# Cross-attention on one core: the output projection of a batch moved one step earlier in the next batch

## The chip, the core and the metric

The kernel runs on one core of one Trainium2 chip. The metric is the time of one execution on the device in microseconds (us), as the median of several runs. Engines are called by the profile's names: PE is TensorE (matrix products), PEld its weight loads, DVE is VectorE, ACT is ScalarE, POOL is GpSimd, SP is SyncE, which here only issues DMAs.

## The reference

For each of 8 batches, 100 query rows of width 128 attend to 1444 context rows of width 128 through 16 heads of 64:

```python
qh = (q @ W_qs).reshape(B, Lq, 16, 64)
kh = (k @ W_ks).reshape(B, k.shape[1], 16, 64)
vh = (v @ W_vs).reshape(B, v.shape[1], 16, 64)
attn = softmax(einsum('bqhd,bkhd->bhqk', qh, kh) / 8)
out = einsum('bhqk,bkhd->bqhd', attn, vh).reshape(B, Lq, 1024)
x = out @ fc_w + fc_b + q
return (x - mean(x)) * rsqrt(var(x) + 1e-5) * ln_g + ln_b
```

Here q is x[8, 100, 128], and k and v are both ctx[8, 1444, 128]; everything is float32.

## The kernel before

**What is computed.** The weights are merged once: A[h] = W_q[h] W_k[h]^T / 8 and M[h] = W_v[h] fc_w[h]. Then the scores of a head are (x A[h]) ctx^T, what a head attends to is softmax(scores) ctx, and the output of a batch is the sum over heads of attended[h] M[h]. Most operands are split into a high and a low fp32r part, and a product is three matmuls (high by high, high by low, low by high). The output projection (`project_out`, L909) and the transposes are plain fp32.

**Tiles and steps.** The 16 x 100 = 1600 query rows of a batch make 13 tiles of up to 128 rows. A batch is 13 steps, t = 0 to 12, one per tile. In step t PE computes the scores of tile t + 1 in three chunks of keys (512, 512, 420; L692 to L694), transposes the exponentials of tile t chunk by chunk into two PSUM banks (L822), and then takes a few of the 12 key slots of the context product (L900 to L904) of the group of tiles before. The groups are tiles 0-2, 3-5, 6-8 and 9-12. The list `PRODUCT_SLOTS` gives the slots of each step: 5 in step 3, 3 in step 4, 4 in step 5. The first tile of a group (0, 3, 6, 9) is not transposed by PE: POOL splits its weights into 16-bit halves (`halve`, L604), SP issues DMA transposes (L499), and POOL joins the halves (`join`, L612). DVE (`high_part`, L1215, at the beginning of step t + 2) and ACT (L1029, at the beginning of step t + 3) round it to the high part, and POOL subtracts (`low_part`, L620).

**What runs beside PE.** For each tile DVE takes three chunk maxima (L1071) and the tile's maximum (L1075), ACT then exponentiates three chunks (L943). For a tile that PE transposed, ACT copies each chunk from its PSUM bank to the high part (L1038) and DVE subtracts the low part (L1203, and L1207 for the last 36 keys). PE may transpose chunk c only when DVE has done the low part of two chunks before, since there are two banks. Scores and side work go through a ring of five PSUM banks in the order in which PE issues them; PE waits until the bank's last content was read.

**Side work.** After the product of a step PE does the step's entries of the table `SIDES`, in the order of its list: "ctxT" (transposes of the next context), "Q" (queries of coming batches), "X" (transposes of x), "M", and "proj", the output projection of the batch before. DVE and ACT read the results: DVE one step later (`step_before`, between the low parts of chunks 1 and 2), ACT at the end of the same step. For "proj" DVE runs `normalise` (L1122 y, L1125 neg_mean, L1127 z, which is written into x_in), ACT at the end of step `PROJ_STEP` + 1 the sum of squares (L1000), and DVE in step `PROJ_STEP` + 2, after the first chunk maximum, `variance` (L1132). The rest of the layer norm is done for batches 0 to 6 together at the end.

**What stands around it.** DVE multiplies each finished product by the reciprocals into `attended` (`attend`, L1111, L1115) at the first step of a group, ahead of everything else of that step; the product of the next group waits for it before its first slot. Group 3 of batch b - 1 is attended in step 3 of batch b, so that `attended` is then whole. In batch 1, step 3 also has the entry ("X", 1): the transposes of x for batches 4 to 7 (L711). After its part of tile 0 of batch 1, POOL waits for these (L671) and adds fc_b to all of x_in (L675), before it goes on to tile 3. Batches 2 and 3 have a "Q" in steps 3 and 5. ACT exponentiates tile 5 only when POOL has halved tile 3 (L1052), since the two share a buffer. Batch 0 has no projection; that of the last batch is done in its own tail.

```python
PROJ_STEP = 4
SIDES = [{t: NEXT_CTX.get(t, []) + ([("proj", 0)] if kind and t == PROJ_STEP else []) for t in range(13)}
         for kind in range(LAST)] + [{PROJ_STEP: [("proj", 0)]}]
for kind, t, e in ((0, 3, ("M", 1)), (0, 3, ("M", 2)), (0, 4, ("M", 3)), (1, 3, ("X", 1))):
    SIDES[kind][t].append(e)
```

Of the kernel before, what the change touches and what calls it, by code (L numbers as in the profile page):

```python
# [42 lines left out]

PRODUCT_SLOTS = [4, 4, 4, 5, 3, 4, 4, 4, 4, 4, 3, 2, 3]

PROJ_STEP = 4

# [12 lines left out]
NEXT_CTX = {6: [("ctxT", 0)], 8: [("ctxT", 1)], 10: [("ctxT", 2)]}  # L62
# [3 lines that stand above are left out]
# [7 lines left out]
def cross_attention(nc, x, ctx, w_q, w_k, w_v, fc_w, fc_b, ln_g, ln_b, out):  # L73
# [140 lines left out]
    with ExitStack() as stack:  # L214
# [722 lines left out]
        def _(act):  # L937
# [60 lines left out]
            def sum_squares(count):  # L998
                act.wait_ge(mean_ready, count)
                act.activation(squared[:, :], y[:, :], ACT.Square, bias=neg_mean[:, 0:1], accum_out=squares[:, :])\  # L1000
                   .then_inc(squares_ready, 1)

            def side(b, t, kind):
                if t == PROJ_STEP + 1 and kind:
                    sum_squares(b)
                for what, n in sides(kind, t):
                    src = bank((what, t, n), kind)
                    if (what, n) in BY_ACT:
                        copy_start((what, n), src)
                    elif what == "Q":  # L1010
                        set_high(src, n)
                    elif what == "X":
                        xT_high(src, n)
                    elif what == "ctxT":
                        ctxT_high(src, b + 1, n)
# [52 lines left out]
        def _(dve):  # L1068
# [61 lines left out]
            def variance(b, count):  # L1130
                dve.wait_ge(squares_ready, count)
                dve.tensor_scalar(var[:, bass.ds(b, 1)], squares[:, :], 1.0 / V, LN_EPS, ALU.mult, ALU.add)\  # L1132
                   .then_inc(var_ready, 1)
# [47 lines left out]
            def body(b, kind):  # L1181
                first, last = kind == 0, kind == LAST
                for t in range(TILES):
# [4 lines left out]
                    def next_maximum(c):  # L1188
                        if last and t == TILES - 1:
                            return  # L1190
                        tile, bb = (0, b + 1) if t == TILES - 1 else (t + 1, b)
                        chunk_maximum(bank(("s", t + 1, c), kind), bb, tile, c)
                        if c == CHUNKS - 1:
                            tile_maximum(bb, tile)
# [40 lines left out]
                    next_maximum(0)  # L1235
                    if t == PROJ_STEP + 2 and not first:
                        variance(b - 1, b)
# [69 lines left out]
```

## Time and profile before

| | |
|---|---|
| median of 3 runs | 616.33 us (615.25 to 622.21) |
| profiled execution, its own time | 616.01 us |
| its span, first to last instruction | 614.0 us |
| mean granted TensorE clock | 0.999 |
| busy: PE, PEld | 591.6 us (96%), 520.3 us (85%) |
| busy: DVE, POOL, ACT | 480.7 us (78%), 410.4 us (67%), 405.6 us (66%) |
| output projections (L911) | 256 matmul records, 29.8 us in all, 7 of 8 within the batches |

A row of the timeline is: start, duration, engine, line, operation, out<-in, shapes, how many; in brackets the engine's idle time before it and what ended it. Matmuls overlap, so the time that one takes from its neighbours is read from start to start. Times are us from the start of the span.

### The profile page before, as it was taken

What the parts mean: (1) busy time and instruction counts of PE and PEld (TensorE: products, weight loads), DVE (VectorE), ACT (ScalarE), POOL (GpSimd) and SP (SyncE); (2) the same over time, 40 slices, a digit from 0 to 9 for tenths busy, and PEclk for the clock granted to TensorE, in tenths of its full rate; (3) what the DMA queues carried; (4) which work ended last, traced back from release to release, by engine and by line L of the source; (5) the groups of instructions that cost most, each with busy time, mean ns of one, the idle gap of its engine ahead of it and who ended that gap; (6) DMA issues with size and microseconds to landing.
All of it is one profiled execution on the core that took longest, in us unless ns stands there. A gap on an engine that the chain in (4) does not pass through costs nothing.

```text
span 614.0 us, 10890 instructions
## 1 busy us (share of the span) xinstructions
PE 591.6 (96%) x3498; PEld 520.3 (85%) x3498; DVE 480.7 (78%) x1044; ACT 405.6 (66%) x1082; POOL 410.4 (67%) x467
## 2 busy tenths in 40 slices
PE   8989998989999999999999999999999999999997
PEld 7778977978889988898978988798888988889886
DVE  4758986758878788787997688887887779886884
ACT  3757775747767577675776577665776667676671
POOL 5185555596768666796658867497667866597670
PEclk9999999999999999999999999999999999999999
DMA  6023576656636645476534434345343453232221
GB/s 195 30 58 103 140 154 147 124 123 159 145 93 142 165 98 140 97 128 168 126 66 98 115 92 92 62 100 130 80 78 71 90 141 84 65 65 44 64 66 45
DMA packets 152266, 64.19 MB, mean 105 GB/s; under 512 B 135494, under 2 KB 149522, under 8 KB 152210
## 3 DMA queue, kind: packets, MB, share of 16 engines
q1 hardware_dynamic: 151922, 62.51, 44.8%
q10 hardware_dynamic: 288, 0.98, 0.4%
q8 instruction: 29, 0.48, 0.4%
q14 instruction: 27, 0.22, 0.2%
HBM read 27.15 MB, written 11.93 MB: 64 GB/s over the span
## 4 chain that ended last, share of the span: by engine, by line
PE 63%; DVE 22%; ACT 6%; DMA 3%; issue 3%; POOL 3%; SPq 0%; POOLq 0%; DVEq 0%; ACTq 0%
PE tbank L822 10%; DVE mx L1071 7%; PE ring L692 7%; PE pv L900 7%; PE pv L902 7%; PE pv L901 7%; PE ring L693 7%; PE ring L694 7%; DVE wt_lo L1203 6%; PE ring L911 4%; ACT weights L943 3%; ACT wt_hi L1038 2%; DMA turned<-joined 1%; DVE wt_hi L1215 1%; DVE attended L1111 1%
## 5 line engine op out<-in xcount | busy, mean ns | idle before, releaser
L1071 DVE TENSOR_REDUCE mx<-ring 128x1 f32<-128x512 f32 (+1 forms) x309 | 191.2, 652 | 70.1 <-PE ring L694 68.9
L943 ACT ACTIVATE weights<-ring,neg_max 128x512 f32<-128x512 f32 (+1 forms) x309 | 200.8, 661 | 58.7 <-DVE neg_max L1075 54.6
L1038 ACT ACTIVATE wt_hi<-tbank 128x512 fp32r<-128x512 f32 (+1 forms) x219 | 126.3, 577 | 124.0 <-PE tbank L822 78.9
L612 POOL COPY joined<-turned 128x768 uint16<-128x768 uint16 x124 | 127.1, 1064 | 59.5 <-DMA turned<-joined 59.1
L1203 DVE TENSOR_TENSOR wt_lo<-tbank,wt_hi 128x512 fp32r<-128x512 f32 (+3 forms) x219 | 131.6, 613 | 26.8 <-ACT wt_hi L1038 26.4
L620 POOL TENSOR_TENSOR wt_lo<-joined,wt_hi 128x384 fp32r<-128x384 f32 x124 | 114.3, 943 | 52.4 <-DVE wt_hi L1215 37.8
L692 PE MATMUL ring<-ctxT_hi,q_hi 128*128 128x512 f32 (+1 forms) x309 | 133.5, 432 | 3.5 <-DVE xT_lo L1087 2.7
L604 POOL COPY joined<-weights 128x768 uint16<-128x768 uint16 x124 | 100.6, 839 | 50.6 <-ACT weights L943 47.3
L822 PEld LDWEIGHTS tbank<-ident,weights 128*128 128x128 f32 (+1 forms) x803 | 94.5, 140 | 42.5 <-issue 18.9
L822 PE MATMUL tbank<-ident,weights 128*128 128x128 f32 (+1 forms) x803 | 124.8, 271 | 5.3 <-DVE wt_lo L1203 4.7
L900 PE MATMUL pv<-wt_hi,ctx_hi 128*128 128x384 f32 (+1 forms) x341 | 124.5, 365 | 5.6 <-DVE attended L1111 4.2
L693 PE MATMUL ring<-ctxT_lo,q_hi 128*128 128x512 f32 (+1 forms) x309 | 117.9, 382 | 0.0
L902 PE MATMUL pv<-wt_lo,ctx_hi 128*128 128x384 f32 (+1 forms) x341 | 117.5, 345 | 0.0
L901 PE MATMUL pv<-wt_hi,ctx_lo 128*128 128x384 f32 (+1 forms) x341 | 117.5, 345 | 0.0
L694 PE MATMUL ring<-ctxT_hi,q_lo 128*128 128x512 f32 (+1 forms) x309 | 117.4, 380 | 0.0
L900 PEld LDWEIGHTS pv<-wt_hi,ctx_hi 128*128 128x128 f32 x341 | 64.1, 188 | 9.9 <-issue 6.8
L692 PEld LDWEIGHTS ring<-ctxT_hi,q_hi 128*128 128x128 f32 x309 | 58.3, 189 | 11.5 <-DVE xT_lo L1087 3.1
L694 PEld LDWEIGHTS ring<-ctxT_hi,q_lo 128*128 128x128 f32 x309 | 58.0, 188 | 9.3
L901 PEld LDWEIGHTS pv<-wt_hi,ctx_lo 128*128 128x128 f32 x341 | 64.3, 189 | 1.1
L902 PEld LDWEIGHTS pv<-wt_lo,ctx_hi 128*128 128x128 f32 x341 | 64.0, 188 | 1.3
L943 ACT ACTIVATION_READ_ACCUMULATOR weights<-ring,neg_max 128x1 f32 x309 | 62.4, 202 | 0.0
L693 PEld LDWEIGHTS ring<-ctxT_lo,q_hi 128*128 128x128 f32 x309 | 58.7, 190 | 2.7
(133 smaller groups left out, 608.2 us busy)
## 6 DMA issues: line engine op xcount, KB each, us to landing
q_hi<-q_store_hi SPq DMA_DIRECT2D x28, 200.0 KB, 2.6
q_lo<-q_store_lo SPq DMA_DIRECT2D x28, 200.0 KB, 2.9
ctx_in<-in_ctx_dram SPq DMA_DIRECT2D x7, 704.0 KB
recip_rows<-recip_line SPq DMA_DIRECT2D x24, 192.0 KB, 3.7
q_store_hi<-stage SPq DMA_DIRECT2D x16, 200.0 KB, 2.6
q_store_lo<-stage SPq DMA_DIRECT2D x16, 200.0 KB, 3.7
q_store_hi<-stage SPq DMA_DIRECT2D x16, 150.0 KB, 2.9
q_store_lo<-stage SPq DMA_DIRECT2D x16, 150.0 KB, 3.5
```

The lines of the kernel that those rows point to most:

```text
L612: pool.tensor_copy(words.rearrange("p (k h) -> p h k", h=2), source[:, :, :].rearrange("p (h s) r -> p h (s r)", h=2)).then_inc(joined_don ...
L692: pe.matmul(o, q_hi[:, lhs], ctxT_hi[:, parity, keys], start=True, stop=False)
L693: pe.matmul(o, q_hi[:, lhs], ctxT_lo[:, parity, keys], start=False, stop=False)
L694: pe.matmul(o, q_lo[:, lhs], ctxT_hi[:, parity, keys], start=False, stop=True).then_inc(scores_ready, 1)
L822: done = pe.transpose(dst[:, i, 0:r], weights[0:r, t % 2, keys_of(s)], ident[0:r, 0:r])
L900: pe.matmul(pv[:, 0:w], ctx_hi[:, s, :], hi, start=(s == 0), stop=False)
L901: pe.matmul(pv[:, 0:w], ctx_lo[:, s, :], hi, start=False, stop=False)
L902: done = pe.matmul(pv[:, 0:w], ctx_hi[:, s, :], lo, start=False, stop=False)
L943: done = act.activation(weights[:, t % 2, START[c]:START[c] + WIDTH[c]], src[:, 0:WIDTH[c]], ACT.Exp, bias=neg_max[:, t:t + 1], accum_out= ...
L1038: act.activation(wt_hi[g % 2][:, CS * c:CS * c + CS, at:at + r], tbank[k % TBANKS][:, :, 0:r], ACT.Copy).then_inc(wt_hi_done, 1)
L1071: dve.tensor_reduce(mx[:, t, c:c + 1], src[:, 0:WIDTH[c]], AX.X, ALU.max).then_inc(chunk_max, 1)
L1203: done = dve.tensor_tensor(wt_lo[g % 2][:, part, at:at + r], tbank[k % TBANKS][:, 0:n, 0:r], wt_hi[g % 2][:, part, at:at + r].bitcast(F32) ...
```

## The change

The constant that names the step of the projection goes from 4 to 3. With it go PE's entry "proj" in `SIDES` (ahead of "X" in batch 1 and ahead of "Q" in batches 2 and 3), DVE's `normalise` (from step 5 to step 4), ACT's sum of squares (from the end of step 5 to the end of step 4) and DVE's `variance` (from step 6 to step 5). The ring's banks are handed out in the new order.

```diff
 PRODUCT_SLOTS = [4, 4, 4, 5, 3, 4, 4, 4, 4, 4, 3, 2, 3]
 
-PROJ_STEP = 4
+PROJ_STEP = 3
```

## Rows read from the trace of the kernel before

**Rows 1.** The page, part 1: busy time of the engines, share of the span, instructions.

```profile
PE 591.6 (96%) x3498; PEld 520.3 (85%) x3498; DVE 480.7 (78%) x1044; ACT 405.6 (66%) x1082; POOL 410.4 (67%) x467
```

**Rows 2.** The waits: engine, line, releaser: us in total, times, longest.

```profile
DVE wt_hi L1215 <- POOL joined L612: 6.3, 3, 5.6
POOL x_in L675 <- PE ring L711: 3.9, 1, 3.9
```

**Rows 3.** Timeline of PE in batch 1, steps 3 to 7.

```profile
120.20 0.51 PE L711 MATMUL ring<-ident,x_in 100*128 100x100 f32 x4
...
125.73 0.44 PE L900 MATMUL pv<-wt_hi,ctx_hi 128*128 128x384 f32 x1 [1.14 <-POOL wt_lo L620]
...
135.06 0.52 PE L822 MATMUL tbank<-ident,weights 128*128 128x128 f32 x3 [1.69 <-DVE wt_lo L1203]
...
143.04 0.50 PE L692 MATMUL ring<-ctxT_hi,q_hi 128*128 128x512 f32 x1 [0.45 <-DVE stage L1081]
```

**Rows 4.** The chain of waits in the same stretch: start, duration, what.

```profile
116.87 3.88 issue
...
133.04 0.55 DVE wt_hi L1215
```

**Rows 5.** Timeline of PE in batch 5, steps 4 to 7.

```profile
416.81 3.65 PE L911 MATMUL ring<-M,attended 128*100 128x128 f32 x32
420.22 0.47 PE L692 MATMUL ring<-ctxT_hi,q_hi 128*128 128x512 f32 x1
...
422.94 0.36 PE L694 MATMUL ring<-ctxT_hi,q_lo 128*128 128x420 f32 x1
423.13 0.49 PE L822 MATMUL tbank<-ident,weights 128*128 128x128 f32 x3
...
427.11 0.35 PE L694 MATMUL ring<-ctxT_hi,q_lo 128*128 128x420 f32 x1
428.12 0.41 PE L900 MATMUL pv<-wt_hi,ctx_hi 128*128 128x384 f32 x1 [0.65 <-DVE attended L1111]
...
434.05 0.52 PE L822 MATMUL tbank<-ident,weights 128*128 128x128 f32 x3 [0.29 <-DVE wt_lo L1203]
```

**Rows 6.** Timeline of DVE in batch 5, steps 4 to 6.

```profile
412.79 0.69 DVE L1071 TENSOR_REDUCE mx<-ring 128x1 f32<-128x512 f32 x1 [1.36 <-PE ring L694]
...
417.30 0.55 DVE L1215 TENSOR_SCALAR wt_hi<-joined 128x384 fp32r<-128x384 f32 x1
...
422.25 0.69 DVE L1203 TENSOR_TENSOR wt_lo<-tbank,wt_hi 128x512 fp32r<-128x512 f32 x1 [0.38 <-ACT wt_hi L1038]
...
424.75 0.28 DVE L1122 SCALAR_TENSOR_TENSOR y<-ring,x_in 100x128 f32<-100x128 f32 x1
...
426.01 0.55 DVE L1203 TENSOR_TENSOR wt_lo<-tbank,wt_hi 128x384 fp32r<-128x384 f32 x1
...
427.30 0.67 DVE L1111 TENSOR_TENSOR attended<-pv,recip_rows 128x384 f32<-128x384 f32 x1
```

**Rows 7.** Line L1127 over the whole span: minimum, median, maximum in ns.

```profile
L1127 DVE SCALAR_TENSOR_TENSOR x_in<-y,neg_mean,rows_in x8: 352/822/825, 137.2 to 610.5; 100x128 f32<-100x128 f32 x8
```

**Rows 8.** Timeline of POOL in batch 5, steps 5 and 6.

```profile
419.66 1.05 POOL L612 COPY joined<-turned 128x768 uint16<-128x768 uint16 x1 [0.68 <-DMA turned<-joined]
...
425.12 1.66 POOL L604 COPY joined<-weights 128x768 uint16<-128x768 uint16 x2 [2.51 <-ACT weights L943]
```

**Rows 9.** Timeline of DVE in batch 2, step 4 and the beginning of step 5.

```profile
201.63 0.56 DVE L1081 TENSOR_TENSOR stage<-ring,stage 128x400 fp32r<-128x400 f32 x1
...
202.99 1.01 DVE L1215 TENSOR_SCALAR wt_hi<-joined 128x384 fp32r<-128x384 f32 x2
```

**Rows 10.** Timeline of PE in batch 2, steps 6 and 7.

```profile
212.87 0.35 PE L694 MATMUL ring<-ctxT_hi,q_lo 128*128 128x420 f32 x1
213.34 0.41 PE L900 MATMUL pv<-wt_hi,ctx_hi 128*128 128x384 f32 x1
...
216.29 0.50 PE L692 MATMUL ring<-ctxT_hi,q_hi 128*128 128x512 f32 x1 [0.16 <-DVE stage L1081]
```

## The prediction

> **What bounds the kernel.** I read the page's first part, the waits, PE's timeline with its idle times, then DVE, POOL and the chain of waits around the gaps. PE is busy 96% of the span [rows 1], and its timeline shows it issuing without a break through most steps. So time is PE's work, which the change leaves as it is, plus PE's gaps, and only gaps can come or go. Near the moved work they are few. Batch 1 has three: 1.14 in step 4, 1.69 in step 5, 0.45 at the beginning of step 7 [rows 3]. The chain says why: POOL stands still for 3.88 [rows 4] until PE has transposed x in step 3, adds fc_b to x_in [rows 2], and is then late for the rest; DVE waits 5.6 for its joined halves [rows 2]. Batches 4 to 7 each have two like those of batch 5: 0.65 in step 6, where the product waits for `attended`, and 0.29 in step 7 [rows 5]. From start to start the first is more: 0.19 after a 420-column matmul is the step when nothing is late (422.94 to 423.13), and here it is 1.01, so 0.82 is lost [rows 5]. Batches 2 and 3 lose 0.28 in step 6 by the same reading (0.47 less 0.19) and 0.16 by the idle column in step 7, some 0.3 from start to start [rows 10].
>
> **PE, the projection itself.** 3.41 from its start to the next scores (416.81 to 420.22) [rows 5]. It goes from the end of step 4 to the end of step 3 of seven batches: step 3 is 3.41 longer, step 4 as much shorter, and step 5 starts when it did. Its wait for `attended` costs nothing: the product earlier in step 3 has already waited for it. Its bank was last read by the exponentials or queries of step 2. In batches 2 and 3 the "Q" behind it is 3.41 later, and so are its two stores on SP; they fall behind the context loads and ahead of query loads that wait for later scores anyway. No other DMA of SP hangs on "proj".
>
> **DVE, batches 4 to 7.** Scores of step 4 now come 3.41 later, so DVE's first maximum of step 4 moves from 412.79 to 416.20; step 4's pairs of matmul and low part keep their spacing. From that maximum to the first high part of tile 3 is 4.51 (412.79 to 417.30) [rows 6]. Into it comes `normalise`: 1.26 from y to the next low part (424.75 to 426.01) [rows 6], of which 0.82 is z, whose durations run from 0.35 to 0.82 [rows 7]. The long ones stood beside POOL: in batch 5 z ended at about 426.1, just after the first of POOL's two copies begun at 425.12 (half of 1.66) [rows 8]. In its new place z starts at about 420.3; POOL's last join ends at 420.7 [rows 8], and after it POOL must wait for DVE's own high parts. In the other batches the join ends earlier or starts later. So z takes 0.35, at most 0.5: `normalise` is 1.26 - 0.82 + 0.35 = 0.8. I keep 1.26 as the upper end; below 0.8 nothing in the rows goes.
>
> The Trainium skill (SBUF — State Buffer, "SBUF: two separate sides") says that a DVE operation with two SBUF inputs and a POOL operation that reads SBUF exclude each other for a whole instruction. z reads y and rows_in, so by that rule it costs 0.8 wherever POOL idles and 1.26 or more beside a running copy; the trace's ends of z beside POOL's copy agree. With POOL idle the sum is the one below; with a busy POOL it is the first rival.
>
> Then follow two high parts (1.01 [rows 9]), the maximum of tile 6 (0.69) and the first low part of tile 5 (0.69) [rows 6]: 416.20 + 4.51 + 0.8 + 1.01 + 0.69 + 0.69 = 423.9. `variance` slips in between for a tenth. PE wants the bank of that low part at 423.13 [rows 5], where before the low part was done at 422.94 [rows 6], without a gap. So **a new gap in step 5** of some 0.9: 3.41 of DVE's idle time has gone from step 5 to step 4, where it helps nobody.
>
> It is paid back. `normalise` no longer stands in step 5, so `attended` comes at 427.30 + (0.95 late) - 1.26 = 427.0 and ends at 427.7, while PE reaches it at 427.30 + 0.9 = 428.2: the loss of 0.82 is gone. DVE's and ACT's work for step 7 then starts 0.1 to 0.2 earlier than before, so most of the 0.29 goes too. Net: 0.9 - 0.82 - 0.2 = -0.1 a batch, four times: -0.4.
>
> **Batches 2 and 3** have the queries' low part (0.48, from 201.63 to the next, 0.56 long) in the same place of DVE [rows 9]: gap 1.4. Paid back are 0.28 and 0.3 in steps 6 and 7 [rows 10]: 0.8 a batch, 1.6.
>
> **Batch 1.** The transposes of x stand behind the projection, so they move from 120.20 [rows 3] to 123.61. POOL's addition follows, and from there POOL does not idle until the joins: all of it is 3.41 later. PE's slot at 125.73 is also 3.41 later, so its wait stays 1.14 and step 5 starts as before. But DVE's high part at 133.04 [rows 4] hangs on POOL's join and moves to 136.45, and with it the transposes at 135.06 [rows 3]: +3.4. (ACT's exponentials of tile 5, which wait for POOL's halves, also come 3.4 later and cost PE about 1 of this earlier.) In step 7 the 0.45, some 0.6 from start to start, is then covered, because DVE is rid of `normalise`: **+2.8**. Nearest bounds: 0, if POOL's delay were covered, and 3.5.
>
> ACT's sum of squares (0.4) goes to where ACT waits for PE's transposes of step 5. That costs nothing; uncovered it would be 0.4 a batch.
>
> **Sum:** 2.8 + 1.6 - 0.4 = +4.0 on the profiled execution's 616.01 (span 614.0 and 2.0 around it): 620.0. The median of the runs is 0.3 higher, so **620.2 us**, slower by 0.6%. A measurement of this kernel can tell about 1% (6.2 us) from no change, so this counts as the same.
>
> **Rivals.**
> - *z runs beside POOL after all* (place: DVE, step 4; decides when a POOL copy is running as z starts). For it: six of eight z took the long time [rows 7]. Against it: POOL's last join ends before or just behind z. Price 0.47 a batch in batches 2 and 3, and 0.5 in batches 4 to 7: +2.9, so 623.1. Chance 0.16.
> - *The other side, slower: nothing is paid back* (place: DVE, step 6). If `attended` and the maxima behind it come later by as much as the step-5 gap, the old waits stay and the new ones are added. It decides if DVE reaches `attended` later than PE reaches its product, near 428.2. Price: 3.4 + 2 x 1.85 + 4 x 1.35 = 12.5, so 628.8. Against it: 1.26 of DVE's work leaves exactly that stretch. Chance 0.05.
> - *Batch 1 costs nothing* (place: POOL, the addition to x_in). If POOL had slack of 3.4 between the addition and the joins, or x were transposed ahead of the projection, only 1.6 - 0.4 would remain, less 0.6: 617. Against it: the chain runs through POOL there [rows 4], and "proj" is first in the list. Chance 0.06.
> - *It gains*: gaps of step 4 and 5 go with nothing new. All gaps named sum to 3.3 + 2 x 0.6 + 4 x 1.1 = 9, so 607 at best; it needs DVE to be free in step 5. Chance 0.04.
>
> **From these to the numbers.** My forecast has 0.65 (618.5 to 621.5); 0.04 is left for what I do not see. The range 617.0 to 623.3 takes in the first and the third rival. Over 1% slower (above 622.5): the second rival, most of the first: 0.16. Over 1% faster: 0.03. Within: 0.81.
>
> **What would show it.** In batch 1: the addition at about 124.2, DVE's wait for the joins still long, PE's gaps in step 5 grown by about 3.4 together, none at step 7. In batches 2 to 7: a gap of 0.8 to 1.5 in step 5, for the low part (L1203); no wait for `attended` in step 6; z mostly near 0.35. Wrong would be: z at 0.82, the step-6 waits still there, or step 5 without a gap, which would mean that DVE had room that I do not see.

## The result and the profile after

The changed kernel takes **622.08 us** (median of 22 runs, 619.81 to 625.65) where the kernel before, on the same chip, takes 617.33 (22 runs, 615.22 to 622.21): a ratio of **1.0085 [1.0067, 1.0102]** (in brackets the 95% interval). It is slower by 0.85%: the interval is clear of no change, though this is less than the 1% that the prediction took as what a measurement can tell. Forecast were 620.2 us (617.0 to 623.3) and "within 1%". Ratios leave out one execution of 1676 us, of the kernel with X ahead of the projection. The profiled execution took 621.59 us (span 619.5, mean granted clock 0.995); that of before 616.01 (span 614.0, clock 0.999), so 5.6 us are to be found.

The page of the changed kernel, part 1 (busy time, share of the span, instructions), answers to [rows 1]:

```profile
PE 592.8 (96%) x3498; PEld 522.5 (84%) x3498; DVE 481.1 (78%) x1044; ACT 405.0 (65%) x1082; POOL 410.1 (66%) x467
```

The work is the same; PE is busy 1.2 us longer (591.6 before), which for equal instructions means that some ran slower. The rest is in the gaps. The waits of the changed kernel (us in total, times, longest):

```profile
PE tbank L822 <- DVE wt_lo L1203: 11.2, 13, 3.7
POOL x_in L675 <- PE ring L711: 7.7, 1, 7.7
DVE wt_hi L1215 <- POOL joined L612: 2.4, 2, 2.0
PE pv L900 <- DVE attended L1111: 1.5, 1, 1.5
```

Against [rows 2]: POOL's wait for the transposes of x grew from 3.9 to 7.7; DVE's wait for the joins fell from 6.3 to 2.4; the product waits for `attended` once (at the beginning of batch 1, a wait that the kernel before has too) where it did five times (4.2 in all); and the transposes wait 11.2 in all for the low parts, the longest 3.7 (4.7 and 1.7 before). To see where this weighs, the distance from the first scores of one batch to those of the next, read off PE's timelines of the two kernels:

| batch | before | after | difference | forecast |
|---|---|---|---|---|
| 1 | 78.79 | 83.08 | +4.29 | +2.8 |
| 2 | 73.29 | 74.62 | +1.33 | +0.8 |
| 3 | 72.79 | 73.43 | +0.64 | +0.8 |
| 4 to 6 | 70.55, 70.63, 70.63 | 70.35, 70.30, 70.33 | -0.20, -0.33, -0.30 | -0.1 each |
| 7 and the end | 86.93 | 86.53 | -0.40 | -0.1 |

With 0.45 by which batch 1 starts later this makes +5.5. The 0.45 is no effect of the change: batch 0 has the same instructions in both, and in the five profiled executions that run the changed kernel's batch 0 the next batch starts anywhere from 89.92 to 92.54. Batch 1 is the case.

**Batch 1.** PE's timeline (start, duration, line, form; the idle time before and its releaser in brackets), steps 3 to 5; it answers to [rows 3]:

```profile
124.06 0.51 PE L711 MATMUL ring<-ident,x_in 100*128 100x100 f32 x4
...
129.57 0.44 PE L900 MATMUL pv<-wt_hi,ctx_hi 128*128 128x384 f32 x1 [1.14 <-POOL wt_lo L620]
...
132.67 0.66 PE L822 MATMUL tbank<-ident,weights 128*128 128x128 f32 x4 [1.09 <-ACT weights L943]
...
138.96 0.62 PE L822 MATMUL tbank<-ident,weights 128*128 128x128 f32 x3 [3.68 <-DVE wt_lo L1203]
...
140.55 0.52 PE L900 MATMUL pv<-wt_hi,ctx_hi 128*128 128x384 f32 x1
140.87 0.52 PE L901 MATMUL pv<-wt_hi,ctx_lo 128*128 128x384 f32 x1
```

The gap of step 4 is unchanged. Step 5 had one gap of 1.69; now it has 1.09 (for the exponentials) and 3.68 (for the low part). And after the long one the products start every 0.32 instead of every 0.18. Three stretches of the same core say why (busy times of the engines, granted clock after them, DMA share and rate last):

```profile
130.00:138.90 8.90, 4.19 (x23) 2.89 (x21) 6.46 (x10) 3.60 (x11) 8.04 (x12) 1.00 0.45 108
138.90:142.60 3.70, 3.64 (x14) 3.67 (x15) 2.87 (x8) 2.74 (x8) 3.70 (x5) 0.55 0.82 247
142.60:150.00 7.40, 7.40 (x43) 6.68 (x42) 4.90 (x9) 4.67 (x12) 5.60 (x7) 1.00 0.79 212
```

The granted clock is 1.00 while PE works and waits, 0.55 in the 3.7 us behind the wait (most of it at the lower level, 1.2 GHz), and 1.00 again. Ten matmuls at 0.14 extra are 1.4 to 1.5 us. The Trainium skill (TensorE: Matmul & The Clock Gate, "Wait — 56ns, not 53.3ns?") puts the distance of matmuls at the lower level at the columns over 1.2 GHz, which makes an estimate of 0.32 us for 384; the trace has 0.32.

POOL and DVE in the same stretch, from their timelines:

```profile
124.65 2.38 POOL L675 TENSOR_TENSOR x_in<-x_in,rows_in 100x1024 f32<-100x1024 f32 x1 [7.68 <-PE ring L711]
...
128.53 1.69 POOL L620 TENSOR_TENSOR wt_lo<-joined,wt_hi 128x384 fp32r<-128x384 f32 x2
130.15 1.59 POOL L604 COPY joined<-weights 128x768 uint16<-128x768 uint16 x2
131.71 0.82 POOL L585 TENSOR_TENSOR ctx_hi<-ctx_in,one 128x384 fp32r<-128x384 f32 x1
...
134.85 2.94 POOL L612 COPY joined<-turned 128x768 uint16<-128x768 uint16 x3
...
129.45 3.23 DVE L1127 SCALAR_TENSOR_TENSOR x_in<-y,neg_mean,rows_in 100x128 f32<-100x128 f32 x1
...
135.93 0.55 DVE L1215 TENSOR_SCALAR wt_hi<-joined 128x384 fp32r<-128x384 f32 x1 [2.00 <-POOL joined L612]
136.88 0.55 DVE L1215 TENSOR_SCALAR wt_hi<-joined 128x384 fp32r<-128x384 f32 x1 [0.39 <-POOL joined L612]
```

POOL idles until x is transposed, adds fc_b at 124.65 and then works with no pause above 0.1 to the joins at 134.85; DVE's second high part comes at 136.88 (133.04 before [rows 4]; 136.45 was forecast, and all is 0.4 later), its low parts behind it, and PE's transposes at 138.96. In between z, 0.35 by itself, lasts 3.23: it starts while POOL computes a low part and ends at 132.68, just after POOL's `ctx_hi` (132.53). Here that costs nothing, since DVE then waits 2.00 for the joins.

**Batches 4 to 7.** PE in batch 5, steps 5 and 6, to be held against [rows 5]:

```profile
430.62 0.52 PE L822 MATMUL tbank<-ident,weights 128*128 128x128 f32 x3 [0.81 <-DVE wt_lo L1203]
...
434.63 0.36 PE L694 MATMUL ring<-ctxT_hi,q_lo 128*128 128x420 f32 x1
434.83 0.34 PE L900 MATMUL pv<-wt_hi,ctx_hi 128*128 128x384 f32 x1
```

The new gap is there, 0.96 from start to start (0.95 to 0.98 in the four batches), and the wait for `attended` is gone: 0.20 from the scores to the product, where it was 1.01. The wait of step 7 is gone too. In batches 2 and 3 the step-5 gap is 1.32 and 1.33. Batch 2 has a gap that batch 3 has not, in step 10 (PE, DVE and POOL, from their timelines):

```profile
238.49 0.51 PE L692 MATMUL ring<-ctxT_hi,q_hi 128*128 128x512 f32 x1 [0.32 <-DVE ctxT_lo L1099]
...
236.73 0.98 DVE L1248 TENSOR_TENSOR wt_hi<-joined,wt_hi 36x128 fp32r<-36x128 f32 x1
...
236.74 0.82 POOL L604 COPY joined<-weights 128x768 uint16<-128x768 uint16 x1
```

A small DVE operation with two SBUF inputs, 0.29 in the median of its 31 times, came within 0.01 us of a POOL copy and ended 0.15 after it. Nothing of the change stands near; only the phase of the engines is another. Line L1127 over the span answers to [rows 7] (minimum, median, maximum in ns):

```profile
L1127 DVE SCALAR_TENSOR_TENSOR x_in<-y,neg_mean,rows_in x8: 351/352/3226, 129.4 to 616.1; 100x128 f32<-100x128 f32 x8
```

### The profile page after: what moved, and what is told of

It reads as the page before. It is cut to its first block, busy times and chain, and to the rows that moved or that the text cites. A ratio compares the mean times of both kernels' runs of the same rounds, so it can differ in the third digit from the quotient of the medians.

```text
span 619.5 us, 10890 instructions
## 1 busy us (share of the span) xinstructions
PE 592.8 (96%) x3498; PEld 522.5 (84%) x3498; DVE 481.1 (78%) x1044; ACT 405.0 (65%) x1082; POOL 410.1 (66%) x467
## 4 chain that ended last, share of the span: by engine, by line
PE 68%; DVE 19%; ACT 3%; issue 3%; POOL 2%; DMA 2%; SPq 1%; ACTq 0%; POOLq 0%; DVEq 0%
PE tbank L822 10%; PE pv L900 8%; PE pv L901 8%; PE pv L902 8%; PE ring L692 8%; PE ring L693 7%; PE ring L694 7%; DVE wt_lo L1203 6%; DVE mx L1071 6%; PE ring L911 4%; DVE wt_hi L1215 2%; ACT wt_hi L1038 2%; PE ring L700 1%; ACT weights L943 1%; PE ring L733 1%
## 5 line engine op out<-in xcount | busy, mean ns | idle before, releaser
L822 PE MATMUL tbank<-ident,weights 128*128 128x128 f32 (+1 forms) x803 | 125.2, 272 | 12.9 <-DVE wt_lo L1203 11.2
L692 PEld LDWEIGHTS ring<-ctxT_hi,q_hi 128*128 128x128 f32 x309 | 58.4, 189 | 11.2 <-DVE xT_lo L1087 3.1
```

The lines of the kernel that those rows point to most:

```text
L692: pe.matmul(o, q_hi[:, lhs], ctxT_hi[:, parity, keys], start=True, stop=False)
L822: done = pe.transpose(dst[:, i, 0:r], weights[0:r, t % 2, keys_of(s)], ident[0:r, 0:r])
```

## The experiments

My theory: the loss is two separate things. In batch 1 x reaches POOL 3.4 us late, and the long wait of PE costs once more by the clock. In all batches the scores of step 4 come 3.4 us later, and the chain of DVE behind them, with `normalise` in it, ends after PE wants its bank. The rivals are named with each run.

**X ahead of the projection.** In step 3 of batch 1 the transposes of x go first:

```diff
-    SIDES[kind][t].append(e)
+    SIDES[kind][t].insert(0 if e[0] == "X" else len(SIDES[kind][t]), e)
```

> The change, but with the transposes of x ahead of the projection in step 3 of batch 1. My theory (the long gaps of batch 1 come from POOL, which waits for these transposes): POOL's addition to x_in starts at about 121 instead of 124.65, PE's two gaps in step 5 of batch 1 shrink from 1.25 + 3.84 (start to start) to about 1.9 together, the granted clock stays at 1.00 after them, and the total is about 4.3 below the changed kernel: ratio to the kernel before 1.001, within 0.002. Rival (the gaps come from the projection's place alone, wherever x stands): both gaps as they are, ratio 1.0085.

Measured: 620.22 us, ratio 1.0051 [1.0031, 1.0072] (before in these runs: 617.38). The trace is that of a second run of the same kernel, with its own expectation:

> A second look at the kernel that has the transposes of x ahead of the projection: its ratio was 1.0051 instead of 1.001 and its clock 0.987 to 0.994, which its trace should explain. Theory now: in batch 1 z (two SBUF inputs) of step 4 runs into POOL's unbroken row of work and is held for more than one POOL instruction, 3 to 5 us, so that PE still gets one gap of 3 to 4 in step 5 and the clock falls after it. Rival: z is short, the two gaps of step 5 sum to 1.9 as in the kernel before, and the clock falls only at the wait for attended in step 0 of batch 1, which all kernels share.

That execution took 620.31 us. DVE, POOL and PE in its batch 1:

```profile
130.36 4.45 DVE L1127 SCALAR_TENSOR_TENSOR x_in<-y,neg_mean,rows_in 100x128 f32<-100x128 f32 x1
...
121.60 2.36 POOL L675 TENSOR_TENSOR x_in<-x_in,rows_in 100x1024 f32<-100x1024 f32 x1 [5.89 <-PE ring L711]
...
131.77 2.95 POOL L612 COPY joined<-turned 128x768 uint16<-128x768 uint16 x3
...
135.73 1.09 PE L822 MATMUL tbank<-ident,weights 128*128 128x128 f32 x4 [3.55 <-DVE wt_hi L1207]
```

POOL's addition did come 3 us earlier, and PE waits 3.55 all the same. The joins are no longer late, but z now is: it starts at 130.36, within POOL's row from 121.60 to 134.72 (no pause above 0.1), and ends 0.09 after the last of the three joins. The low part behind it (134.73) is what PE waits for, and behind that wait the granted clock falls again, to 0.50. So the expectation of 1.001 fell: x late was one cause, and with it gone the rival of the prediction, z beside POOL, took its place.

**`normalise` at the head of DVE's step 4**, in batches 2 to 7, when DVE still waits for the scores:

```diff
+                    if t == PROJ_STEP + 1 and kind >= 2:
+                        normalise(bank(("proj", PROJ_STEP, 0), kind), b - 1, b)
                     next_maximum(0)
```

(and taken out of `step_before` there.)

> The change, but from batch 2 on DVE runs normalise at the head of step 4, before the first maximum, where it waits for PE anyway, instead of between two low parts. My theory (the new gap in step 5 is normalise standing in DVE's full stretch): the gap of batches 4 to 7 falls from 0.97 by about 0.8 to 0.1 to 0.2, that of batches 2 and 3 from 1.33 to about 0.5; six times 0.8 is 4.8, so the ratio to the kernel before is about 1.001 (batch 1 stays at its 4.3). Rival (the gap comes from the scores of step 4 being 3.41 later, and normalise only passes by): gaps stay near 1, ratio 1.0085.

Measured: 624.36 us, 1.0121 [1.0079, 1.0163], against an expected 1.001: no better than the change itself (the two intervals overlap). In batches 2 and 3 the step-5 gap halves (1.33 to 0.66; 0.5 was expected). In batches 4 to 7 it falls from 0.96 to 0.3, but step 4 has a new one. Batch 5:

```profile
423.46 2.27 DVE L1127 SCALAR_TENSOR_TENSOR x_in<-y,neg_mean,rows_in 100x128 f32<-100x128 f32 x1
...
422.66 2.98 POOL L612 COPY joined<-turned 128x768 uint16<-128x768 uint16 x3
...
427.08 0.52 PE L822 MATMUL tbank<-ident,weights 128*128 128x128 f32 x3 [1.33 <-DVE wt_lo L1203]
```

Again z ends 0.09 after POOL's row (425.73 and 425.64), 1.9 late. DVE had nothing else to do there, but POOL had not paused. Batches 4 to 6 take 0.8 more each than in the changed kernel. (Of the 3.4 us by which this trace is longer, 2.7 stand in batch 1, which the edit leaves as it was.)

**The kernel before, with X one step earlier** (projection at the end of step 4, as it was):

```diff
-(1, 3, ("X", 1))
+(1, 2, ("X", 1))
```

> The kernel before, with the transposes of x for batches 4 to 7 in step 2 of batch 1 instead of step 3; the projection stays in step 4. My theory (already before the change batch 1's gaps in steps 4, 5 and 7 were POOL standing still for the transposes of x): POOL's wait of 3.9 goes, PE's gaps of 1.31, 1.85 and 0.7 (start to start) go almost wholly, about 3.5 less: ratio 0.9945. Rival (they come from DVE or from the DMA transposes): the gaps stay, ratio 1.000.

Measured: 614.59 us, 0.9955 [0.9926, 0.9984]. In its trace, an execution of 618.74 us, the gaps of steps 4 and 5 of batch 1 are gone, that of step 7 is 0.15, and steps 3 to 7 take 29.93 instead of 33.56. The batch as a whole is no shorter there (79.54), because in step 0, ahead of all this, PE waits 3.11 for `attended` (1.58 before) and the granted clock is 0.50 behind that wait.

**The changed kernel with the same edit:**

> The change, with the transposes of x in step 2 of batch 1. Theory (all of batch 1's loss is POOL's wait for these transposes, and the rest of the change costs almost nothing): no gap above 1 in steps 4 to 7 of batch 1; batches 2 to 7 as in the changed kernel (gaps of 1.33 and 0.97 in step 5, none in steps 6 and 7); against the kernel before, 3.5 less in batch 1, 1.3 more in batches 2 and 3, 1.2 less in batches 4 to 7: ratio 0.9945, with the same experiment on the kernel before at 0.9955. Rival (normalise in step 4 costs in every batch without being paid back): 0.9955 + 6 x 1.1 of 617, 1.006.

Measured: 616.47 us, 0.9972 [0.9950, 0.9995], against an expected 0.9945 (before in these runs: 617.83). Batch 1 falls from 83.08 to 77.46, although in this trace too the granted clock falls in step 0, which takes 8.48 instead of 6.64. Its only gap behind step 0, and POOL's wait, in the timeline and the waits of this kernel:

```profile
135.88 0.52 PE L822 MATMUL tbank<-ident,weights 128*128 128x128 f32 x3 [0.81 <-DVE wt_lo L1203]
...
POOL x_in L675 <- PE ring L711: 1.7, 1, 1.7
```

From step 3 on batch 1 now looks like batches 4 to 7, with a gap of 0.97 from start to start. Batches 2 to 7 are as in the changed kernel (but for batch 2, which without the chance hold of step 10 takes 74.02, +0.73 on the kernel before). So the loss of batch 1 is POOL's wait for x and what follows from it: with x early its gaps go in both kernels, and the two differ by 0.17%, inside the intervals.

**PE kept busy in the wait.** Fifteen matmuls of zeros into a bank that is free then, in step 5 of batch 1:

```diff
+                        if kind == 1 and (t, c) == (5, 2):
+                            wait_for_bank(("s", t + 2, 0), b, kind)
+                            for _ in range(15):
+                                pe.matmul(bank(("s", t + 2, 0), kind)[:, 0:P], zeros[:, :], zeros[:, :],
+                                          start=True, stop=True)
```

> The change, with 15 matmuls of zeros into a free bank in the long wait in step 5 of batch 1 (about 3.2 of its 3.8, taking 0.21 each); their result is overwritten. My theory (the products after the wait were slow because the granted clock fell to half): the clock in the stretch after the wait is 1.00, a product matmul takes 0.18 from start to start instead of 0.32, and the total falls by about 1.5: ratio to the kernel before 1.006, mean clock 0.998 or more and less spread from run to run. Rival (they were slow because transfers were running at 0.82 of the DMA engines in that stretch): the products still take 0.32, and the ratio stays 1.0085 or is higher.

Measured: 619.74 us, 1.0047 [1.0022, 1.0072]; the interval still touches that of the change. The spread did not shrink as expected (618.20 to 623.73, mean clock 0.992 to 1.000). The trace is plainer (lines below the edit are 5 higher, and each matmul of zeros has two records):

```profile
134.10 3.51 PE L818 MATMUL ring<-zeros 128*128 128x128 f32 x30
137.89 0.55 PE L827 MATMUL tbank<-ident,weights 128*128 128x128 f32 x3 [0.27 <-DVE wt_lo L1208]
...
138.91 0.34 PE L905 MATMUL pv<-wt_hi,ctx_hi 128*128 128x384 f32 x1
139.09 0.34 PE L906 MATMUL pv<-wt_hi,ctx_lo 128*128 128x384 f32 x1
```

The transposes wait for the same low part as before the edit, but the products behind it start every 0.18, and the step (first scores of tile 6 to those of tile 7) takes 10.98 where it took 12.55. From 137.80 to 141.50 the granted clock is 1.00, at a DMA share of 0.87, so the rival, busy transfers, falls. So 1.57 us of the loss was the clock, and it came from PE standing still in the wait. Batch 1 now takes 81.35.

**z alone left in step 5**, with the rest of `normalise` in step 4 (`scaled` is z, taken out of `normalise`; the diff shows one place of two):

```diff
                     step_before(b, t - 1, kind)
+                    if t == PROJ_STEP + 2 and not first:
+                        scaled(b - 1)
```

> The change, with only y and its mean in step 4 and z left where it was before, in step 5 between the low parts of chunks 1 and 2. Theory (the gap of step 5 is DVE's chain, and z's part of it is 0.3 to 0.35): gaps of batches 4 to 7 fall from 0.97 to about 0.65, of batches 2 and 3 from 1.33 to 1.0; batch 1 keeps its gaps, since there DVE waits for POOL's joins after z; z itself takes 0.5 to 0.8 again beside POOL's copies, and the waits in step 6 may come back by what z takes: total 1 to 2 below the changed kernel, ratio 1.006. Rival (z costs nothing in step 4): gaps unchanged, ratio 1.0085.

Measured: 624.17 us, 1.0114 [1.0075, 1.0152], against an expected 1.006. PE in batch 4, steps 5 and 7 (lines 4 higher):

```profile
360.73 0.52 PE L822 MATMUL tbank<-ident,weights 128*128 128x128 f32 x3 [0.56 <-DVE wt_lo L1207]
...
370.65 0.52 PE L822 MATMUL tbank<-ident,weights 128*128 128x128 f32 x3 [0.15 <-DVE wt_lo L1207]
```

The step-5 gap falls by 0.26 (from 0.82 to 0.56 by the idle column, step 5 from 6.04 to 5.79), nearly the 0.3 to 0.35 that was expected of z; but step 7 gets it back (5.58 to 5.83), and the batch is as long as in the changed kernel (70.37 against 70.35). In batches 2 to 7 z takes 0.34, not the 0.5 to 0.8 that was expected. So z costs a quarter of a us in either place, and moving it back gains nothing. That the median is 2 us above the change, these rows do not explain. The trace is 1.4 longer, and batch 1 starts 1.7 later in it, behind instructions that the edit does not touch. It is left open.

**Two products moved behind the scores.** The changed kernel with X early, and two of the key slots of step 3 (each three matmuls at 0.18, 0.53 us) taken in step 4:

```diff
-PRODUCT_SLOTS = [4, 4, 4, 5, 3, 4, 4, 4, 4, 4, 3, 2, 3]
+PRODUCT_SLOTS = [4, 4, 4, 3, 5, 4, 4, 4, 4, 4, 3, 2, 3]
```

> As the last one, and two slots of the context product moved from step 3 to step 4 (3, 5, 4 instead of 5, 3, 4). Theory (the gap in step 5 comes from scores of step 4 that are 3.41 later, with all of DVE's chain behind them): 1.06 of the shift is given back, so the gap of batches 4 to 7 goes from 0.97 to about 0 and that of batches 2 and 3 from 1.33 to about 0.3, and the waits of steps 6 and 7 stay away; 4 x 1 + 2 x 1 less: ratio 0.985. Rival (the step-5 gap hangs on normalise or on POOL alone): gaps as before, ratio 0.9945; or the later slots wait for POOL's low parts and a new gap appears in step 4.

Measured: **611.64 us** (610.09 to 613.22), 0.9894 [0.9867, 0.9920]: faster than both kernels, but short of the expected 0.985. Its waits, PE's gaps from step 3 on in batch 1, and z in batches 4 and 5:

```profile
PE tbank L822 <- DVE wt_lo L1203: 3.7, 12, 0.5
...
121.46 3.74 PE L911 MATMUL ring<-M,attended 128*100 128x128 f32 x32 [0.84 <-DVE xT_lo L1087]
...
134.49 0.52 PE L822 MATMUL tbank<-ident,weights 128*128 128x128 f32 x3 [0.48 <-DVE wt_lo L1203]
...
347.02 0.79 DVE L1127 SCALAR_TENSOR_TENSOR x_in<-y,neg_mean,rows_in 100x128 f32<-100x128 f32 x1
...
416.73 0.35 DVE L1127 SCALAR_TENSOR_TENSOR x_in<-y,neg_mean,rows_in 100x128 f32<-100x128 f32 x1
```

The scores of step 4 come 1.06 earlier, and the step-5 gap falls to 0.62 in batch 2, 0.37 in batch 3, about 0.35 in batches 4, 6 and 7, and nothing in batch 5. What is left follows z: it takes 0.79, 0.78 and 0.79 beside a join of POOL in batches 4, 6 and 7, and 0.35 in batch 5, where POOL pauses; in batches 2 and 3 it takes 0.59 and 0.35. Where z is longer by 0.24 to 0.44, the gap is longer by 0.25 to 0.37 (batch 2 against 3, the others against 5). So the prediction's first rival, z beside POOL, does come in here, and z is in the chain that PE waits for. In all, batches 2 to 7 and the end take 4.8 us less than with X early alone. Is that the slots' own gain, which the kernel before could have had as well?

**The same slots with the projection where it was** (the kernel before, X early, slots 3 and 5):

> The projection at the end of step 4, as before, X in step 2 of batch 1 and the two products moved from step 3 to step 4 (slots 3, 5 in place of 5, 3). Theory (the two products make up for the 3.41 us by which the scores of step 4 come later once the projection stands ahead of them; without that move there is nothing to make up, and the kernel only shifts 2.1 us of PE's work behind those scores): nothing is gained over X early alone, ratio to before 0.994 to 1.005, and PE meets a wait in step 4 or 5 of batches 2 to 7 that it did not have. Rival (the slots help wherever the projection stands, and the moved projection has no part in the gain): 0.985 to 0.990, with PE's waits of steps 6 and 7 smaller than before.

Measured: 618.54 us, 1.0016 [0.9988, 1.0044] (before in these runs: 618.04). DVE and PE in batch 1, then PE in batches 2 and 4:

```profile
119.14 2.11 DVE L1248 TENSOR_TENSOR wt_hi<-joined,wt_hi 36x128 fp32r<-36x128 f32 x1
...
121.91 0.62 PE L692 MATMUL ring<-ctxT_hi,q_hi 128*128 128x512 f32 x1 [2.06 <-DVE xT_lo L1087]
...
197.38 0.50 PE L692 MATMUL ring<-ctxT_hi,q_hi 128*128 128x512 f32 x1 [0.27 <-DVE stage L1081]
...
345.74 0.52 PE L822 MATMUL tbank<-ident,weights 128*128 128x128 f32 x3 [0.40 <-DVE wt_lo L1203]
...
360.18 0.42 PE L900 MATMUL pv<-wt_hi,ctx_hi 128*128 128x384 f32 x1 [0.64 <-DVE attended L1111]
...
366.12 0.52 PE L822 MATMUL tbank<-ident,weights 128*128 128x128 f32 x3 [0.30 <-DVE wt_lo L1203]
```

(The text on record counts 2.1 us for the two products; three matmuls at 0.18 are 0.53 a product, so it should read 1.06. The theories do not hang on it.) The old waits of steps 6 and 7 stay as they were [rows 5], and step 4 waits anew: without the projection and the two products step 3 is short, and PE wants its bank in step 4 before DVE has done the low part (345.74). Batches 2 to 7 and the end take 3.5 us more than with X early alone. The rival fell. In batch 1 this trace has a loss that is not the slots' doing: the small DVE operation L1248, 0.29 by itself, takes 2.11 beside three POOL operations in a row, the low part of x behind it comes late, PE waits 2.06, and the granted clock falls to 0.58. How many of the other executions had it, no trace shows. The four kernels with X early make a table of ratios:

| | slots 5, 3 | slots 3, 5 |
|---|---|---|
| projection in step 4 | 0.9955 | 1.0016 |
| projection in step 3 | 0.9972 | **0.9894** |

The slots lose 0.6% with the projection in step 4 and win 0.8% with it in step 3, and in the traces the 3.5 and the 4.8 us of batches 2 to 7 come to the same. Neither edit is good or bad by itself: what counts is when the scores of step 4 come, and how much work PE has behind them before it wants the first bank of step 5.

**The changed kernel with the slots alone** (X stays behind the projection):

> The changed kernel with the slots 3, 5 alone; X stays behind the projection in step 3 of batch 1. Theory (two separate losses: X late in batch 1, and the scores of step 4 late everywhere): batches 2 to 7 as with X early and the slots, a step-5 wait of 0.3 to 0.7; in batch 1 X comes 2.1 us earlier than in the changed kernel, so the wait of 3.7 in step 5 shrinks to 1.5 to 2 and the granted clock does not fall there: ratio to before 0.993 to 0.998. Rival (batch 1's wait depends on the projection itself and not on X): the wait of 3.7 and the half clock stay, ratio 1.000 to 1.003.

Measured: 616.58 us, 0.9980 [0.9956, 1.0004]. PE and POOL in batch 1:

```profile
139.32 0.52 PE L822 MATMUL tbank<-ident,weights 128*128 128x128 f32 x3 [3.69 <-DVE wt_lo L1203]
...
124.97 2.39 POOL L675 TENSOR_TENSOR x_in<-x_in,rows_in 100x1024 f32<-100x1024 f32 x1 [7.71 <-PE ring L711]
```

Batches 2 to 7 are as with X early and the slots, as the theory said. In batch 1 its step failed: the wait stays at 3.69, and the granted clock falls behind it (0.61 from 139.20 to 143.00). Counted from the batch's start, x comes 0.88 earlier (32.91 after it, 33.79 in the changed kernel), and PE reaches its wait as much earlier, because the two products fill what was its gap of 1.14 in step 4. The wait hangs on the distance between x and step 5, and that did not change. That it hangs on the projection itself, the rival, is excluded by the run with X early.

## Why the prediction was right in size, and where its steps missed

The measured 622.08 lies in the range, but above the 618.5 to 621.5 to which the forecast itself gave 0.65. Of the 1.9 us between it and 620.2, 1.0 is the kernel before, which took 617.33 in these 22 runs and 616.33 in the three that the forecast was built on. (The forecast's own terms, 616.33 and 4.0, add to 620.3.) The change itself cost 4.75 by the medians, where 4.0 was forecast, and that this is so near is in part luck: the misses below have opposite signs.

- **PE bound, only gaps count; the projection moves 3.41 from step 4 to step 3.** As said: in batch 5 step 3 went from 4.61 to 8.02, step 4 from 8.33 to 4.99.
- **Batches 4 to 7, -0.1 each.** The new gap (0.9 forecast, 0.95 to 0.98 measured) and both paybacks are there. The net is -0.2 to -0.4 (-1.2 in the sum instead of -0.4), mainly because the payback in step 7 was larger than the 0.2 put down for it: the step went from 5.98 to 5.56 in batch 5.
- **Batches 2 and 3, +0.8 each.** The gap of 1.4 is 1.32 and 1.33, and batch 3 lost 0.64. Batch 2 lost 1.33; some 0.5 of it is the low part of the next context that came late in step 10, behind L1248 beside POOL's copy. No term stood for that. With X early, where this hold did not happen, the two lose 0.73 and 0.63.
- **Batch 1, +2.8: the term that was mis-sized.** Its mechanism holds at each place: the addition at 124.65 (forecast 124.2, and all starts 0.4 later), the two gaps of step 5 together 5.09 by starts, against 1.85, so +3.24 (forecast +3.4); nothing at step 7. The runs with X early show that x at POOL is the cause. What was missing is the half clock behind the wait, 1.5 us, which the matmuls of zeros take away: with them batch 1 takes 81.35, +2.56. The prediction had the wait grow by 3 us and more, and priced only its length. In the kernel before, PE waits 1.69 at this place [rows 3], and the granted clock stays at 1.00 behind it (from 135.06 to 138.70); so its rows did not show the price, and the prediction set no bound for it.
- **z at 0.35.** Right in six of the seven that moved (the eighth, in the tail, took 0.35 before too). But the step "after its last join POOL must wait for DVE, so z takes 0.35, at most 0.5", with 1.26 for the whole `normalise` as upper end, did not hold in batch 1: z took 3.23, and `normalise` 3.66 from y to the next operation. The assumption behind it, that z waits at most for one running instruction of POOL, was wrong; and in batch 1 POOL was late and busy at that place, while the step was read off batch 5. It cost nothing there by luck, as DVE waited for the joins anyway; in the runs with X first and with `normalise` first the same hold was what decided (4.45 and 2.27).
- **Rivals.** "Nothing is paid back" fell with the waits of step 6. "Batch 1 costs nothing" fell: x ahead of the projection is not enough, x a step earlier is. "z beside POOL" did not come in batches 2 to 7 of this kernel, but it did in three of the experiments. "It gains" did not come by this change alone, but with two more edits.

The sum then: forecast +4.0, in the two profiles +5.5. The clock in batch 1 gives +1.5, the start of batch 1 +0.45 (chance), batches 2 and 3 +0.4, batches 4 to 7 -0.8.

## What to carry to other kernels

Moving work on the engine that bounds the kernel cost nothing by itself here; price such a move by which producer comes later for whom, and look for the other moves that restore the distance (here two products behind the scores, and x one step earlier), before the move is judged alone. A long wait of PE is to be priced at its length and, as a bound, at the matmuls that may then run at the lower clock (here 1.57 us behind 3.68). Before an operation with two SBUF inputs goes into an idle stretch of DVE, look at what POOL does there: beside a row of POOL's work without a pause z took up to 4.45 instead of 0.35. And one profiled execution has losses of its own, such as those of step 0 and of L1248 here, so compare batch by batch, in stretches that the edit reaches.

## What the chip showed that was not expected

**An operation of DVE can be held through several of POOL's.** z, 0.35 by itself, took 3.23 in the changed kernel, 2.27 with `normalise` first and 4.45 with X first, beside rows of POOL with no pause above 0.1, and in the last two it ended 0.09 after the row did. The Trainium skill (SBUF — State Buffer, "SBUF: two separate sides") has the two exclude each other for a whole instruction; the traces agree with an exclusion, read from the starts and ends alone, but a price of one POOL instruction would be too low: here the hold lasted for several, and the measurement decides. In the kernel before, z did get in behind the first of two copies [rows 7, 8]; what lets it in at one place and not at another no run here tells.

**The granted clock falls behind some waits of PE, and the spread of the runs goes with it.** In batch 1 it fell to 0.55 behind the 3.68 us; with the wait filled it did not. It also falls elsewhere: all kernels wait for `attended` in step 0 of batch 1, and there the clock was 0.50 behind 3.11 us (before, X early), 0.62 behind 1.85 (change, X early) and 0.58 behind 1.99 (`normalise` first), but 1.00 behind 2.05 (X first) and behind 1.58 in the kernel before. So the length of the wait alone does not decide it; what does, these runs do not show. Runs of the same kernel differ alike: of the changed kernel's 22 those at a mean clock of 0.995 and 0.996 took 619.8 to 621.6 us, those at 0.988 took 624.4 to 625.7, and none was above 0.996. Of the 29 runs of the kernel before that stood beside the first experiments, those at 0.999 and 1.000 took 615.1 to 617.2, those at 0.992 and 0.993 took 618.5 to 622.5. That the kernel before loses its clock in step 0 too is likely, but its slower runs have no trace.
